# One-hot columns from a compare of two tensors instead of a compare with a per-partition scalar

## The diff under test

The compare of `ids_all` with a per-partition scalar becomes a compare of two tensors, the second of which is the partition's row number, repeated with a step of zero over the tables of the unit and the 256 columns. The output, its buffers and every wait stay as they are.

```diff
                 dve.wait_ge(hot_used, CK * units_before(h) + s + 1)
-                nc.vector.tensor_scalar(onehot[0:VP, s % OH_BUFS, 0:len(units[par][u]), :], ids_buffer(par, u)[0:VP],
-                                        row_no[0:VP, step:step + 1], None, ALU.is_equal).then_inc(hot_ready, 1)
+                to = onehot[0:VP, s % OH_BUFS, 0:len(units[par][u]), :]
+                nc.vector.tensor_tensor(to, ids_buffer(par, u)[0:VP],
+                                        row_no[0:VP, step:step + 1].unsqueeze(2).to_broadcast([VP, len(units[par][u]), CHUNK]),
+                                        ALU.is_equal).then_inc(hot_ready, 1)
```

## The program it belongs to

```python
e = jnp.stack([tbl_0[ids[:, 0]], ..., tbl_25[ids[:, 25]]], axis=1)
combined = jnp.concatenate([dense_output[:, None, :], e], axis=1)
interactions = jnp.einsum('bfd,bgd->bfg', combined, combined)
iu, ju = jnp.triu_indices(F, k=1)
z = jnp.concatenate([dense_output, interactions[:, iu, ju]], axis=1)
h = jnp.concatenate([z, r_dense_output], axis=1)
h = jnp.maximum(h @ W_top1 + b_top1, 0.0)
h = jnp.maximum(h @ W_top2 + b_top2, 0.0)
y = h @ W_top3
```

## Where the time went without the edit

| | |
|---|---|
| time, three runs | 452.38, 452.43, 456.1 us (median 452.43) |
| span of the profiled execution | 451.8 us |
| mean granted clock of TensorE | 0.940 |
| busy: TensorE matmul, weight load | 377.4 us (84%), 349.9 us (77%) |
| busy: VectorE | 223.7 us (50%), 522 instructions |
| busy: ScalarE | 257.7 us (57%) |
| busy: GpSimd | 316.2 us (70%) |

### Profiler output for the unedited kernel

One profiled execution on the slowest core, in us unless ns is written; L12 is line 12 of the kernel. 1 busy time (PEld: TensorE's weight loads), 2 busy tenths in 40 slices (PEclk: granted clock), 3 DMA queues, 4 the chain that ended last, 5 costly groups with the idle time before them and its releaser, 6 DMA issues.

```text
span 451.8 us, 8765 instructions
## 1 busy us (share of the span) xinstructions
PE 377.4 (84%) x2782; PEld 349.9 (77%) x2782; DVE 223.7 (50%) x522; ACT 257.7 (57%) x528; POOL 316.2 (70%) x332
## 2 busy tenths in 40 slices
PE   0537889789998879997898799996998799667997
PEld 0537788678897879887887799896988799566976
DVE  5547685627335644565345725564345734244510
ACT  2235776628557665767457656766456655534542
POOL 4787777777777777777777777777777777774020
PEclk9997999959999999999899989999899989885899
DMA  3573232531225222431225222431234121521040
GB/s 121 158 190 108 74 102 61 173 82 48 60 54 186 70 52 63 162 90 49 59 68 177 61 53 52 167 87 46 59 119 129 52 58 52 177 71 41 9 135 2
DMA packets 32579, 40.42 MB, mean 89 GB/s; under 512 B 21377, under 2 KB 23958, under 8 KB 32532
## 3 DMA queue, kind: packets, MB, share of 16 engines
q0 software_dynamic: 10144, 20.59, 17.4%
q1 hardware_dynamic: 22414, 19.57, 13.6%
HBM read 30.15 MB, written 9.97 MB: 89 GB/s over the span
## 4 chain that ended last, share of the span: by engine, by line
POOL 68%; issue 22%; PE 7%; DMA 2%; ACT 1%; POOLq 0%; SPq 0%
POOL rows L504 68%; PE ps_gram L628 2%; PE ps_mlp L566 2%; PE ps_mlp L571 2%; DMA idx<-in_ids 1%; DMA rows<-in_tbl,idx 1%; PE ps_mlp L576 0%; PE ps_turn L566 0%; ACT h L712 0%; ACT h L707 0%; PE ps_turn L596 0%; POOLq L500 0%; SPq L453 0%; POOLq L496 0%; POOLq L502 0%
## 5 line engine op out<-in xcount | busy, mean ns | idle before, releaser
L504 POOL DMA_INDIRECT rows<-in_tbl,idx x312 | 309.9, 993 | 99.7 <-issue 99.7
L541 PE MATMUL ps_hot<-onehot,tab_hi 125*128 125x256 f32 x416 | 129.8, 333 | 34.0 <-DVE onehot L796 21.9
L628 PE MATMUL ps_gram<-turned 128*128 128x104 f32 x1024 | 142.2, 287 | 8.1 <-ACT turned L661 6.9
L695 ACT ACTIVATE gram<-ps_gram 32x104 f32<-32x104 f32 x256 | 88.1, 344 | 101.7 <-PE ps_gram L628 97.1
L628 PEld LDWEIGHTS ps_gram<-turned 128*128 128x128 f32 x1024 | 135.7, 205 | 13.0 <-issue 8.1
L796 DVE TENSOR_SCALAR onehot<-ids_all,row_no 125x512 fp32r<-125x512 f16 (+1 forms) x224 | 103.9, 482 | 76.8 <-PE ps_hot L541 71.0
L806 DVE COPY gram<-ps_gram 32x104 f32<-32x104 f32 x256 | 87.4, 342 | 96.4 <-PE ps_gram L628 91.2
L541 PEld LDWEIGHTS ps_hot<-onehot,tab_hi 125*128 125x128 f32 x416 | 83.2, 200 | 38.0 <-DVE tab_lo L862 20.1
L541 PE MATMUL ps_hot<-onehot,tab_lo 125*128 125x256 f32 x416 | 112.4, 291 | 0.0
L661 ACT ACTIVATE turned<-ps_turn 128x256 f32<-128x256 f32 (+2 forms) x105 | 84.9, 854 | 28.7 <-PE ps_turn L596 27.7
L541 PEld LDWEIGHTS ps_hot<-onehot,tab_lo 125*128 125x128 f32 x416 | 83.3, 200 | 0.0
(11 more groups left out here) (53 smaller groups left out, 162.7 us busy)
## 6 DMA issues: line engine op xcount, KB each, us to landing
gram_scratch<-gram SPq DMA_DIRECT2D x8, 832.0 KB
rows<-in_tbl,idx POOLq DMA_INDIRECT x312, 2.5
gram<-in_tbl SPq DMA_DIRECT2D x7, 500.0 KB
gram_scratch<-gram SPq DMA_DIRECT2D x8, 384.0 KB
pairs<-gram_scratch SPq DMA_DIRECT2D x92, 26.0 KB
dense_in<-in_r_dense_output SPq DMA_DIRECT2D x16, 64.0 KB
h<-in_W_top SPq DMA_DIRECT2D x2, 256.0 KB, 10.2
w<-in_W_top SPq DMA_DIRECT2D x1, 512.0 KB, 4.1
```

The source lines that it names most:

```text
L504: pool.indirect_dma_start(rows[:, tt % 2, n, :], None, tables[t], bass.IndirectOffsetOnAxis(ap=idx[:, tt, t:t + 1], axis=0)).then_inc(gath ...
L541: last = nc.tensor.matmul(ps_hot[:, n, :], tab[0:VP, u * PAIRED + n, step, :], onehot[0:VP, s % OH_BUFS, n, :], start=(step == 0 and part ...
L628: last = nc.tensor.matmul(ps_gram[kb % 2][:, i * 4 * FM:(i + 1) * 4 * FM], four.rearrange("d b f -> d (b f)"), four[:, :, 1:F], start=True ...
L695: last = nc.scalar.activation(gram_dst(par, tl, kb, j), gram_src(kb, j), ACT.Copy)
```

## Expected

The gathers on GpSimd were taken to bound the kernel. Longer holds by the compares, 25 us against 11, a difference of 14 taken as 10 us, gave 462.5 us, with a range of 454 to 468 us.

## Timing with the edit

New time over old: 1.0115, so slower.

The kernel now takes 458.27 us (median of 4 runs, 457.32 to 459.57), against 453.05 us for the kernel before (4 runs): a ratio of 1.0115, with a 95% interval of 1.0081 to 1.0148, about 5.2 us slower. So the kernel is slower beyond the noise; whether by over 1% the interval leaves open. The profiled execution took 457.49 us with a span of 455.6 us, 3.8 us longer than the span before, at the same mean granted clock of TensorE (0.940).

The account below looks back on a forecast made before the run.

Parts of the forecast that it names:

- That the gathers bound the kernel: GpSimd's 312 gathers and their gaps make up 90% of the chain; none of the 99.7 us idle awaits another engine.
- That VectorE's added work lies off the path: On VectorE, some 38 us of added compare work costs nothing, since the compares already sat idle 62 us, mostly for TensorE.
- That the new compare holds the gathers longer: Gathers starting during a compare wait until about 0.1 us before its end; compares go from 0.496 to 0.69 us.
- The sum: Whole kernel: 10 us more from longer holds by compares, giving 462.5 us, slower by 2.2%, range 454 to 468 us.
- the 38 us behind the last gather: The kernel's end, behind the last gather: it has no compares and stays at 38 us.
- The formula for the mean hold by a compare of length d: Gathers on GpSimd: mean hold 0.057 us per old compare, 0.13 per new; 11 and 25 us over 192.
- The way to the other side: Zero-step row numbers or two-tensor operations hold gathers less, the compares' delay goes, 444 us; faster by over 1%: chance 0.10.

## Afterwards

### Why the prediction was right, and what was mis-sized

**The main cause.** The kernel is paced by its 312 gathers, and a gather that starts while VectorE works on two tensors in SBUF is as a rule held until about 0.12 us before that instruction ends. The change made the compare a two-tensor instruction of 0.694 us in place of a scalar one of 0.496 us, which also held gathers. The compares' holds grew from 7.8 to 16.3 us; the gathers' total, after what other holds gave back, from 309.9 to 313.8 us; the span by 3.8 us. With the scalar compare made to write the number of its matches as well, which takes 0.744 us and holds no gather, the kernel took 443.98 us beside 454.59 us before, which shows that the holds, not the length, are what costs.

**That the gathers bound the kernel: right.** They and their gaps are 90% of the chain of waits before and after, with 99.6 us of gaps that end in no wait for an engine.

**That VectorE's added work lies off the path: right.** The forecast was 38 us of added work; 37.7 were measured. With the counting compare VectorE was busy for 273.2 us, more than the 261.4 of the changed kernel, and the kernel was 10.6 us faster than before the change. With idle memsets behind each compare of the kernel before, which added 14.2 us to VectorE's busy time, it took 452.19 us beside 454.59 us without them.

**That the new compare holds the gathers longer: right in kind.** The price was taken from a subtraction of the same size, 0.692 us, and the compare took 0.694; a step of zero in the second input made it no cheaper. The Trainium skill, VectorE: DVE Perf Modes, section "Why `tensor_tensor` can't do 2×_2P or 4×", says that a two-tensor instruction needs the second read port for its second tensor and so can't use both ports to fetch two elements of one tensor; the traces fit, 0.694 us against 0.496. The Trainium skill, SBUF — State Buffer, section Who interferes with whom, says that VectorE takes the port that it shares with GpSimd when it has two inputs in SBUF (against a GpSimd instruction that reads SBUF) or runs a scalar form in a two-port mode, and that the form that writes its accumulator does not enter such a mode. The traces agree on which forms hold: 16.3, 7.8 and 0.6 us of holds, and the gathers do read SBUF, for their row numbers; the mode itself no run shows. They do not agree where that section tells of a probe in which `tensor_tensor` did not stall a DMA issued by GpSimd: here 61 gathers were stalled by one.

**The sum: too high.** The forecast was 462.5 us, 10 us more than before, with a range of 454 to 468; the kernel took 458.27, inside the range, but the rise was 5.2 us, about half. That the 38 us behind the last gather stay as they are came true (38.1 in both traces). The formula for the mean hold by a compare of length d, (d - 0.12 us) squared / 2.5 us, takes a gather to start at any moment of the compare. It gave about 25 us for the new compares and 11 for the old ones; the difference of 14 had been scaled to 10 by judgement. The compares' own holds grew by 8.5 us, so this term was nearly right, though both figures of the formula were a third or more too high. Gathers met compares about as often as chance says (113 of them; compares run for 35% of the gathers' stretch, so 108 by chance), but not at any moment: in 23 of the 113 the compare began no more than 0.04 us ahead of the gather, and all 23 of those gathers went through unheld. In the kernel before, 15 of 73 went through so, within 0.09 us of the compare's start.

The term that failed is the one left out: all other holds were taken to stay. Holds by the subtractions fell from 7.4 to 3.5 us and the rest from 1.5 to 0.7 us, 4.6 us given back. As many gathers met a subtraction or addition of two tensors (15 before, 14 after), but after the change six of the 14 met it in its first 0.01 or last 0.09 us and were not held (before, one of the 15). Why they fell there is not shown by itself. The kernels with a two-tensor compare have 3.5 and 3.7 us there, those with the plain scalar compare 7.4 and 7.6, and the one with the counting compare 4.8, so it seems to go with the form of the compare; that the longer compares shift when the gathers start against the subtractions is argued, not shown, and a fall of this size may be luck of one trace.

**The way to the other side: wrong, as judged unlikely.** It was that two-tensor operations, or a row number read with a step of zero, hold gathers less than the one subtraction suggested, with 444 us. The two-tensor compares do hold them. That time was reached only by another form of the compare, the scalar one that also counts its matches.

### What to carry to other kernels

Where GpSimd's gathers pace a kernel, VectorE's instructions on two tensors, and here its plain scalar compare too, can cost twice: once in their own time, which may be off the path, and once in the gathers that start while they run. Look at the gathers' own durations in the timeline, and at what VectorE ran when the long ones started; a constant gap between gathers hides this, since no wait is shown. A slower VectorE instruction that leaves the gathers alone can beat a faster one that holds them, and where the holding form has to stay, shorter pieces can hold less (with each compare made as two halves the kernel took 453.74 us, beside 454.59 us before the change). Short pieces that run back to back can still hold one gather through many of them: one was held by eight halves in a row and took 3.58 us.

### What the runs showed of the hardware that was not expected

- The hold has an order. In the changed kernel 25 compares of 512 columns took 0.72 to 0.75 us instead of 0.69, all of them beginning within 0.03 us of a gather's start, and the gather then took its plain 0.94 us. By these rows the gather needs its turn at its start only for some hundredths of a microsecond.
- The plain scalar compare, not the two-tensor one, meets a gather a second time: in the kernel before, compares that began about 0.5 us into a gather took up to 0.70 us instead of 0.49. The two-tensor compares were lengthened at a gather's start only, and the counting ones not at all.
- Writing the count as well takes the scalar compare from 0.496 to 0.744 us, plus 0.083 us for reading the accumulator.
